# A quarter of the field pairs of a DLRM tower computed with the batch on partitions and summed on VectorE

### Which function is being tuned?

```python
e = jnp.stack([tbl_0[ids[:, 0]], tbl_1[ids[:, 1]], ..., tbl_31[ids[:, 31]]], axis=1)  # 2048 x 32 x 64
# for every pair i < j of the 32 fields (496 pairs), with its own 64 x 64 matrix:
p = e[:, ids_x, :]
q = e[:, ids_y, :]
pw = jnp.einsum('bpi,pij->bpj', p, w)
z = jnp.einsum('bpj,bpj->bp', pw, q)                 # 2048 x 496
h = jnp.concatenate([z, dense_ctx], axis=1)          # 2048 x 512
h = jnp.maximum(h @ W_top1 + b_top1, 0.0)            # 512 x 512
h = jnp.maximum(h @ W_top2 + b_top2, 0.0)            # 512 x 256
y = h @ W_top3                                       # 2048 x 1
```

### What does the change do?

Of the 124 units of a tile, 32 are replaced. The 92 that stay ("columns") are computed as before, in another order. The pairs of the others form eight "crosses" of a twin s with a group g of four twins, and each cross is computed for each of the four blocks of 128 batch rows: vT of the twin is the stationary side, the weights of the group (64 x 512) the moving side, so that the projection (128 x 1024, two matmuls) has the batch on partitions. VectorE multiplies it with the gathered rows as they are and sums each run of 64 products with tensor_reduce into z_x (128 x 16). After the last cross of a tile TensorE transposes z_x, and ScalarE copies it into the fourth bank of z_sb. The gathered rows are kept in a ring of three groups of four twins, where it was a ring of eight twins; the rows of a group stay until its last cross is multiplied. z_sb has one copy where it had two. The crosses are spread over the list of units from the first unit of twin 8 on; the sum of a cross comes one unit after its multiply.

```diff
-TB = 512
-TILES = BATCH // TB
-BLOCKS = TB // P
+TILE_BLOCKS = [4, 4, 4, 4]
+TILES = len(TILE_BLOCKS)
+BLOCKS = max(TILE_BLOCKS)
+TB = BLOCKS * P
+FIRST_BLOCK = [sum(TILE_BLOCKS[:t]) for t in range(TILES)]
 TWINS = FIELDS // 2
-LONES = TWINS // 4
+GROUP = 4
+GROUPS = TWINS // GROUP
+GROUP_COLS = GROUP * P
+
+CROSS = {2: [15, 14], 1: [15, 14, 13], 0: [11, 10, 9]}
+PER_CROSS = 4 * GROUP
+CROSSES = [(s, g) for g in sorted(CROSS, reverse=True) for s in CROSS[g]]
 
 
 def pair_row(i, j):
     return i * (2 * FIELDS - i - 1) // 2 + j - i - 1
...
+def column_units():
+
+
+    def keep(a, m):
+        return m not in CROSS.get(a // GROUP, []) or m // GROUP == a // GROUP
+
+    out = []
+    for a in range(TWINS - 1, GROUP - 1, -1):
+        out += [("twin", a, m) for m in range(TWINS - 1, a, -1) if keep(a, m)]
+        if a % GROUP == 0:
+            out.append(("lone", a // GROUP, None))
+    low = range(GROUP - 1, -1, -1)
+    across = [("twin", a, m) for m in range(TWINS - 1, GROUP - 1, -1) for a in low if keep(a, m)]
+    out += across[:8] + [("lone", 0, None)] + across[8:]
+    return out + [("twin", a, m) for m in low for a in low if a < m]
+
+
+COLUMN_UNITS = column_units()
...
+def needs(unit):
+
+    kind, a, m = unit[:3]
+    if kind == "twin":
+        return {a, m}
+    if kind == "lone":
+        return set(range(GROUP * a, GROUP * a + GROUP))
+    return {a}
+
+
+def tile_units(blocks):
+
+
+    start = {g: min(n for n, u in enumerate(COLUMN_UNITS) if u[0] == "twin" and u[1] == GROUP * g)
+             for g in CROSS}
+    queue = [("cross", s, g, blk) for s, g in CROSSES for blk in range(blocks)]
+    out, credit = [], 0.0
+    for n, u in enumerate(COLUMN_UNITS):
+        out.append(u + (None,))
+        if queue and n >= start[queue[0][2]]:
+            credit += len(queue) / max(COLUMNS - VISIT - n, 1)
+            if credit >= 1:
+                out.append(queue.pop(0))
+                credit -= 1
+    return out + queue
+
+
+UNITS = [tile_units(b) for b in TILE_BLOCKS]
+UNIT0 = [sum(len(u) for u in UNITS[:t]) for t in range(TILES + 1)]
+CROSS0 = [sum(len(CROSSES) * b for b in TILE_BLOCKS[:t]) for t in range(TILES + 1)]
...
+GROUP_RING, PROJ_RING, PROD_RING, CROSS_RING = 3, 3, 8, 2
+SUM_LAG = 1
+LEAD = 6
...
+    mid = [(t, unit_of_column(t, n)) for t in range(TILES) for n in range(1, COLUMNS, VISIT)]
+    end = [(t, unit_of_column(t, n)) for t in range(TILES) for n in range(3, COLUMNS, VISIT)]
+
+    def place(t, u):
+        return UNIT0[t] + u
+
+    for t in range(1, TILES):
+        limit = None
+        for k in range(TWINS - 1, -1, -1):
+            m = TWINS - 1 - k
+            first = min(u for u, x in enumerate(UNITS[t]) if turned_for(x) > k)
+            latest = place(t, first) - LEAD
+            spots = [s for s in mid if place(*s) <= latest and s not in after and (limit is None or s < limit)]
+            spot = spots[-1]
+            assert place(*spot) >= last_use(t - 1, m), (t, k, spot, last_use(t - 1, m), UNIT0[t])
+            after[spot] = ("T", t, k)
+            limit = spot
...
+            lone = {h for h in range(GROUPS) if ("T", t, TWINS - 1 - GROUP * h) in out and ("L", t, h) not in out
+                    and place(t, u) >= lone_before(t, h) + SUM_LAG or x[:2] == ("lone", h)}
+            out += [("L", t, h) for h in sorted(lone) if ("L", t, h) not in out]
             out.append(("U", t, u))
-            if u % VISIT < VISIT - 1:
+            while waiting and place(*waiting[0]) + SUM_LAG <= place(t, u):
+                out.append(("S", *waiting.pop(0)))
+            if x[0] == "cross":
+                waiting.append((t, u))
                 continue
-            v = u // VISIT
-            if t:
-                out += [("T", t, k) for k in range(EARLY, TWINS) if turn_visit[k] == v]
-                out += [("M", t - 1, n) for n in range(MLP) if free[n] == v]
-            if t < TILES - 1 and v >= VISITS - EARLY:
-                out.append(("T", t + 1, v - (VISITS - EARLY)))
-            for n in (2 * v - 2, 2 * v - 1):
-                if n >= 0:
-                    out.append(("R", t, n))
+            if (t, u) in after:
+                out.append(after[t, u])
+            if (t, u) in items:
+                out.append(items[t, u])
...
+        rows = sb("rows", [P, GROUP_RING, BLOCKS, GROUP_COLS])
...
+        prod_x = sb("prod_x", [P, CROSS_RING, 2 * GROUP_COLS])
+        z_x = sb("z_x", [P, BLOCKS, P])
...
+                    m = TWINS - 1 - k
+                    landed, _, turn = rows_use(t, k)
+                    if turn >= GROUP_RING:
+
+                        old_t, old_g = (turn - GROUP_RING) // GROUPS, GROUPS - 1 - (turn - GROUP_RING) % GROUPS
+                        pool.wait_ge(s_turn, (turn - GROUP_RING) * GROUP + k % GROUP + 1)
+                        if k % GROUP == 0 and old_g in CROSS:
+                            pool.wait_ge(s_prod, last_cross(old_t, old_g) + 1)
+                    for blk in range(TILE_BLOCKS[t]):
                         for half in range(2):
-                            field = 2 * (TWINS - 1 - k) + half
-                            at = blk * FIELDS + field
+                            field = 2 * m + half
+                            at = (m % GROUP * 2 + half) * EMBED
                             pool.indirect_dma_start(
-                                rows[:, k % GATHER_RING, blk, half * EMBED:(half + 1) * EMBED], None,
-                                tables[field],
-                                bass.IndirectOffsetOnAxis(ap=ids_sb[:, t, at:at + 1], axis=0),
-                            ).then_inc(s_rows[k % GATHER_RING], 16)
+                                rows[:, turn % GROUP_RING, blk, at:at + EMBED], None, tables[field],
+                                bass.IndirectOffsetOnAxis(
+                                    ap=ids_sb[:, FIRST_BLOCK[t] + blk, field:field + 1], axis=0),
+                            ).then_inc(landed, 16)
...
+            def flip(t):
+                act.wait_ge(s_flip, t + 1)
+                wait(act, s_tower, (t - 1) * MLP + H1 // P)
+                act.activation(z_sb[:, CROSS_BANK, 0:width(t)], desk_ps[:, 0:width(t)], ACT.Copy).then_inc(s_flat, 1)
...
+                kind, a, m, _ = UNITS[t][u]
+                U, n = UNIT0[t] + u, nth(t, u)
                 dve.wait_ge(s_proj, U + 1)
 
...
+            def multiply_cross(t, u):
+                _, s, g, blk = UNITS[t][u]
+                U, n = UNIT0[t] + u, nth(t, u)
+
+                dve.wait_ge(s_vt, t * TWINS + TWINS - GROUP * g)
+                dve.wait_ge(s_proj, U + 1)
+                wait(dve, s_sum, n - CROSS_RING + 1)
+                target = rows[:, group_slot(t, g), blk:blk + 1, :].to_broadcast([P, 2, GROUP_COLS])
+                dve.tensor_tensor(prod_x[:, n % CROSS_RING, :].rearrange("p (n c) -> p n c", n=2),
+                                  proj[U % PROJ_RING][:, :, :], target, ALU.mult).then_inc(s_prod, 1)
+
+            def sum_cross(t, u):
+                _, s, g, blk = UNITS[t][u]
+                n = nth(t, u)
+                dve.wait_ge(s_prod, UNIT0[t] + u + 1)
+
+                wait(dve, s_flip, t)
+                at = CROSSES.index((s, g)) * PER_CROSS
+                dve.tensor_reduce(z_x[:, blk, at:at + PER_CROSS],
+                                  prod_x[:, n % CROSS_RING, :].rearrange("p (n c) -> p n c", c=EMBED),
+                                  AX.X, ALU.add).then_inc(s_sum, 1)
+
             for kind, t, n in EVENTS:
-                if kind == "U":
+                if kind == "S":
+                    sum_cross(t, n)
+                elif kind == "U" and UNITS[t][n][0] == "cross":
+                    multiply_cross(t, n)
+                elif kind == "U":
                     multiply(t, n)
...
             def project(t, u):
-                kind, a, m = UNIT_LIST[u]
-                U = t * UNITS + u
+                x = UNITS[t][u]
+                kind, a, m, blk = x
+                U = UNIT0[t] + u
                 wait(pe, s_prod, U - PROJ_RING + 1)
+                pe.wait_ge(s_vt, t * TWINS + max(TWINS - k for k in needs(x)))
                 into = proj[U % PROJ_RING]
-                if kind == "twin":
-                    if m == TWINS - 1:
-                        pe.wait_ge(s_vt, t * TWINS + TWINS - a)
-                        if t == 0:
-                            pe.wait_ge(s_w[W_GROUP[a]], 16)
-                    x = w_at(a, m)
-                    pe.matmul(into[:, 0, :], lhsT=w_sb[0:EMBED, x, :], rhs=vT[0:EMBED, a, :], start=True, stop=True)
-                    pe.matmul(into[:, 1, :], lhsT=w_sb[EMBED:P, x, :], rhs=vT[EMBED:P, a, :],
-                              start=True, stop=True).then_inc(s_proj, 1)
+                if t == 0:
+                    pe.wait_ge(*(s_wlone, 16) if kind == "lone" else (s_w[w_group(x)], 16))
+                if kind == "lone":
+                    for n in range(2):
+                        b = 4 * a + 2 * n
```

(162 more changed lines are left out.)

150 lines of the change are left out of this document (78 added, 72 removed).

### Where does the old version spend its time?

One profiled execution on the slowest core, in us unless ns is written; L12 is line 12 of the kernel. 1 busy time (PEld: TensorE's weight loads), 2 busy tenths in 40 slices (PEclk: granted clock), 3 DMA queues, 4 the chain that ended last, 5 costly groups with the idle time before them and its releaser, 6 DMA issues.

```text
span 885.8 us, 11091 instructions
## 1 busy us (share of the span) xinstructions
PE 837.1 (95%) x4544; PEld 300.2 (34%) x4544; DVE 574.6 (65%) x499; ACT 113.9 (13%) x185; POOL 484.3 (55%) x518
## 2 busy tenths in 40 slices
PE   0379999999999999999999999999999999999988
PEld 0123333333333333333333333333333333333323
DVE  0145788787766656788766565788776656678850
ACT  0011001001212001001031012001131011000111
POOL 6777777777777777735777774333777700000000
PEclk9988999999999999999999999999999999999999
DMA  8311311111111111100111110000111100000000
GB/s 330 99 27 28 97 27 28 26 27 28 28 26 27 28 29 26 27 12 20 25 27 27 27 28 19 13 13 13 26 27 27 27 4 1 1 1 1 1 0 1
DMA packets 18466, 27.62 MB, mean 31 GB/s; under 512 B 8864, under 2 KB 9136, under 8 KB 17776
## 3 DMA queue, kind: packets, MB, share of 16 engines
q0 software_dynamic: 16384, 16.81, 9.7%
q1 hardware_dynamic: 1312, 8.53, 2.5%
q10 hardware_dynamic: 720, 1.58, 0.5%
HBM read 26.87 MB, written 0.01 MB: 30 GB/s over the span
## 4 chain that ended last, share of the span: by engine, by line
PE 91%; POOL 6%; issue 2%; DMA 0%; ACT 0%
PE proj L354 48%; PE z_ps L375 25%; PE desk_ps L388 6%; POOL rows L201 6%; PE desk_ps L339 4%; PE proj L362 3%; PE desk_ps L395 3%; PE proj L388 1%; PE proj L355 1%; PE proj L395 0%; DMA rows<-tbl,ids_sb 0%; ACT z_sb L291 0%; PE desk_ps L401 0%; DMA ids_sb<-ids 0%; ACT h_sb L277 0%
## 5 line engine op out<-in xcount | busy, mean ns | idle before, releaser
L324 DVE TENSOR_TENSOR prod<-proj,vT 128x1024 f32<-128x1024 f32 x480 | 555.6, 1216 | 266.8 <-PE proj L355 266.6
L201 POOL DMA_INDIRECT rows<-tbl,ids_sb x512 | 483.6, 945 | 225.0 <-issue 152.1
L354 PE MATMUL proj<-vT,w_sb 64*128 64x512 f32 x960 | 454.7, 611 | 3.6 <-issue 2.2
L355 PE MATMUL proj<-vT,w_sb 64*128 64x512 f32 x960 | 454.8, 611 | 0.0
L354 PEld LDWEIGHTS proj<-vT,w_sb 64*128 64x128 f32 x960 | 169.6, 188 | 274.1 <-issue 139.6
L375 PE MATMUL z_ps<-prod,sel 128*32 128x512 f32 x1984 | 239.6, 601 | 0.0
L355 PEld LDWEIGHTS proj<-vT,w_sb 64*128 64x128 f32 x960 | 169.6, 188 | 0.0
L256 ACT ACTIVATE vT<-desk_ps 128x512 f32<-128x512 f32 x64 | 38.2, 598 | 477.1 <-PE desk_ps L339 477.1
L375 PEld LDWEIGHTS z_ps<-prod,sel 128*32 128x32 f32 x1984 | 52.3, 109 | 139.0 <-issue 90.7
L339 PE MATMUL desk_ps<-ident,rows 128*128 128x128 f32 x256 | 44.0, 297 | 39.2 <-DMA rows<-tbl,ids_sb 39.1
L339 PEld LDWEIGHTS desk_ps<-ident,rows 128*128 128x128 f32 x256 | 28.3, 146 | 88.8 <-issue 88.8
(11 more groups left out here) (22 smaller groups left out, 53.5 us busy)
## 6 DMA issues: line engine op xcount, KB each, us to landing
rows<-tbl,ids_sb POOLq DMA_INDIRECT x512, 2.4
w_sb<-w_twin SPq DMA_DIRECT2D x1, 1920.0 KB, 13.0
w_sb<-w_twin SPq DMA_DIRECT2D x1, 1856.0 KB, 22.1
w_sb<-w_twin SPq DMA_DIRECT2D x1, 1600.0 KB, 16.9
w_sb<-w_twin SPq DMA_DIRECT2D x1, 1344.0 KB, 8.6
w_sb<-w ACTq DMA_DIRECT2D x1, 1024.0 KB
w_sb<-w_twin SPq DMA_DIRECT2D x1, 960.0 KB, 4.8
w_sb<-w ACTq DMA_DIRECT2D x1, 512.0 KB
```

The source lines that it names most:

```text
L201: pool.indirect_dma_start(rows[:, k % GATHER_RING, blk, half * EMBED:(half + 1) * EMBED], None, tables[field], bass.IndirectOffsetOnAxis(a ...
L324: dve.tensor_tensor(prod[:, U % PROD_RING, :, :], proj[U % PROJ_RING][:, :, :], target, ALU.mult).then_inc(s_prod, 1)
L354: pe.matmul(into[:, 0, :], lhsT=w_sb[0:EMBED, x, :], rhs=vT[0:EMBED, a, :], start=True, stop=True)
L355: pe.matmul(into[:, 1, :], lhsT=w_sb[EMBED:P, x, :], rhs=vT[EMBED:P, a, :], start=True, stop=True).then_inc(s_proj, 1)
```

### How fast was the old version?

| | before |
|---|---|
| time, median of 3 (lowest to highest) | 887.62 us (885.94 to 887.77) |
| profiled execution, its own time | 887.6 us |
| its span in the trace | 885.8 us |
| PE busy | 837.1 us, 95% |
| weight loads (PEld) busy | 300.2 us, 34% |
| VectorE (DVE) busy | 574.6 us, 65% |
| GpSimd (POOL) busy | 484.3 us, 55% |
| ScalarE (ACT) busy | 113.9 us, 13% |
| PE's share of the chain of waits that ended last | 91% |

### What did the forecast say?

It took TensorE to lead in each later tile's first 40 columns, VectorE in the last 52 and in the first tile after the gathers. 228 + 3 x 212 + 36 = 900, less 5: 895 us, range 855 to 918.

### Did it help?

The kernel now needs 3.4% more time.

| | before | after |
|---|---|---|
| time, median | 887.50 us (885.94 to 887.77) | 918.06 us (916.81 to 918.30) |
| span of the profiled execution | 885.8 us | 916.4 us |
| PE busy | 837.1 us | 815.6 us |
| VectorE busy | 574.6 us | 713.3 us |
| GpSimd busy | 484.3 us | 484.0 us |

The kernel is slower: ratio 1.0345, 95% interval 1.0327 to 1.0363. The last line of the table says where. The first tile is 17.7 us longer, the three later ones take 210.0 us each instead of 206.1, 206.2 and 204.4, and the tail (last column to the end) takes 31.0 instead of 31.4 us: 17.7 + 3.9 + 3.8 + 5.6 - 0.4 = 30.6 us, the difference of the spans. The mean granted clock of TensorE is 0.990 in both profiles, so the clock is not the difference.

The account below looks back on a forecast made before the run.

Parts of the forecast that it names:

- two engines with room in their totals: Whole kernel: VectorE goes from 575 to 720 us, PE to about 778; the totals would fit, their distribution does not.
- the second half of a tile: Last 52 columns of a tile: VectorE needs 2.17 us a column, PE 1.74, so VectorE sets 113 us.
- the tensor_reduce of 128x1024: Sums on VectorE: 1.13 us each, 145 us for 128, taken from a same-shape multiply at 1.16 us.
- a later tile 210 us: Each tile after the first: 210 us, where 124 units at 1.64 us took 203 to 207.
- The step that failed: the first tile: First tile: gathers hold it until about 72 us, then VectorE needs 72 x 2.17 = 156 us: 228, as before.
- Two us a tile for buffers that don't bridge a tower step: Later tiles: three projection buffers do not bridge a tower step, some 2 us a tile, making 212 us each.
- A tail of 36: End of the kernel, after the tiles: 36 us.
- Five us off for a reduce that reads no PSUM: VectorE's sums: 5 us less in all because the reduce reads no PSUM, from 900 to 895 us.
- A step that held by luck: Within a tile: sums spread over columns 16 to 88, at 32 per 72 columns, 0.444 a column.
- 97 and 113 us: Parts of a later tile: first 40 columns, led by PE, about 97 us; last 52, VectorE's, 113 us.
- the tower's 24 us a tile: Tower work in each tile: about 24 us, which with the turns lets PE lead in the first 40 columns only.

### Why the forecast had the side right and the size wrong

**Main cause.** VectorE has to do 128 sums of 1.13 us, and they fall where it has no room. With every sum cut to 4 of its 64 products the changed kernel took 862.5 us instead of 918.1, so their length costs 55.6 us. What the change saves otherwise is what that run shows against before, 887.5 - 862.5 = 25 us, less than half of the 62.7 us by which PE's reductions shrank. 55.6 - 25 = 30.6 us, which is the slowdown. Nearly all of the 55.6 us lie where VectorE has hardly a gap: 12.8 to 13.6 us in the second half of each of the three later tiles, and 12.2 us in the first tile, of them 11.0 behind its ninth sum.

**What was right.** The forecast said that two engines with room in their totals (PE about 780 us, VectorE 720) would not fit stretch by stretch, and named the stretch: the second half of a tile. VectorE was busy for 109.07 of 110 us there. It took the tensor_reduce of 128x1024 for 1.13 us; the trace has one instruction every 1.13 us and 154.3 us for 128. It gave a later tile 210 us, and all three took 210.0. The Trainium skill, "VectorE: DVE Perf Modes", section "The perf-mode tier table (the rule you actually need)", gives tensor_reduce its 1x form alone, in each column of its table, and a float32 tensor_tensor the same. By that rule the sum isn't faster than the float32 multiply, and the trace agrees, 1205 ns beside 1213. Nor do gathers slow it: behind the last gather, at 749 us, the sum has a median of 1204 ns, and of 1206 ns in the first 300 us. The Trainium skill, "SBUF — State Buffer", section "Who interferes with whom", says that on this chip tensor_reduce never contends with GpSimd. The two medians agree.

**The step that failed: the first tile.** The forecast let gathers hold it up until 72 us and VectorE for 156 us more, 228 us, "as before". It took 255.5 us, 17.7 more than before. Two things were wrong. First the start: TensorE's busy share and clock up to 80 us were read as an end of the gathers' hold at 72 us. But a gather, of 0.945 us, follows the one before every 1.25 us:

```profile
40.52 0.94 POOL L351 DMA_INDIRECT rows<-tbl,ids_sb  x1 [0.30 <-issue]
41.77 0.95 POOL L351 DMA_INDIRECT rows<-tbl,ids_sb  x1 [0.30 <-issue]
```

So the eight gathers of a twin take 10 us, the eighth twin, which the first cross needs, was turned at 84.2 us, and the first cross was multiplied at 91.6 us, not at 72. From there the tile took 164 us and not 156. Second, the comparison: this late start hit both kernels, but what follows it did not. From 92 us on the kernel before was 146 us of full PE, the changed one 163.5 us in which VectorE was busy for 155.5. The forecast called its 228 us "as before", but the first tile of before ended at 237.8 us. With all sums short that tile ended at 243.2 us: 12.3 of the 17.7 us are the length of the sums, 5.4 are not. And VectorE set the pace only in its second part: up to 142 us, with the first eight sums of each tile short, its work was 40.0 us where it was 46.4, and the ninth sum came at 142.0 us all the same.

**The terms, added up.** First tile 255 instead of 228: 27 us too little. Two us a tile for buffers that don't bridge a tower step: a tile took 210.0 us without them, 6 too much. A tail of 36 that was 31: 5 too much. Five us off for a reduce that reads no PSUM: no run shows this term, the time from start to start is 1.13 us for both kinds, 5 too little. 895 + 27 - 6 - 5 + 5 = 916, the measured span.

**A step that held by luck.** The forecast had the crosses spread evenly over columns 16 to 88, at 0.44 a column. In truth 8 of the 32 stand in the first 40 columns and 24 in the last 52. It gave these two parts 97 and 113 us; in tile 1 they took 94.6 and 115.4 us (255.5 to 350.1 to 465.5), two misses that cancel in the 210. Nor do the rows that it names give the tower's 24 us a tile: (53.4 + 25.8) / 4 is 19.8, and TensorE spent 22.2 us on it, from start to start. A run with the crosses truly even, and the same amounts of everything, took 909.8 us.

**The reading after the result that fell.** It seemed that the second half had about 17 us of free PE a tile. It had less: with short sums it could shrink from 103.4 to 90.6 us only, by 12.8. And not much of that can be used. Tower steps of 7.4 us moved there whole cost 6.8 us, since a step and the reductions behind it keep PE from projecting for 5.5 us and three projection buffers feed VectorE for less; it stood still for 3.31 us. Cut into single matmuls, and at other columns, they cost 4.0, and the kernel took 907.9 us. When 61 us of reduction work were put back on PE, with zeros, the time rose by 39.8 us. So neither engine is simply the limit: the time answered to VectorE's added work (128 sums shortened by 1.0 us each, 128 us, gave 55.6) and to PE's (39.8 of 61), in the same kernel.

**What stays open.** Why the change without the length of its sums gains 25 and not some 60 us isn't settled. In that run a later tile gained 10 us of the 15.4 us that its share of the reductions weighs. Counted from the start of one matmul to the start of the next, the reductions of a tile took 42.1 us there for 57.1 before, but its projections 113.9 for 109.6, and the turning of z_x 0.6. The projections of crosses aren't slower than the others (236 and 238 ns a record), so crosses as such don't cost TensorE more; which wait makes the projections longer is open. The first tile ended at 243.2 us, 5.4 later than before, although it had as many reductions less to do. The columns that crosses replaced were work for the time in which the first gathers ran: VectorE had begun 25 units by 92 us before and 20 in the changed kernel, and TensorE waited for rows for 3.9 us between 60 and 92 us before and for 8.3 us after. That may be the cause in the first tile; no run isolated it.

### What carries over to other kernels?

Work moved from a full engine to a half idle one is priced per stretch, by asking which engine is full where the work will stand, and the first stretch of a kernel needs this as much as the steady one. A high busy share doesn't say that an engine sets the pace: VectorE, busy for 46.4 of 50 us, lost 6.4 us of its work and nothing moved. Idle time of an engine behind a ring of three buffers isn't a store: it takes pieces shorter than what the buffers hold, and even these in part. The pitch of an instruction (start to start) is the price, not its duration: 1.25 us where a gather reads 0.945, 1.13 where a multiply reads 1.21.

### What did the hardware show unexpectedly?

A float32 tensor_reduce of 128x1024 from SBUF costs VectorE as much as a tensor_tensor of that size that reads PSUM: 1.13 us from start to start for both. Cut to 128x64 it reads 208 ns. The granted clock of TensorE was 0.74 between 60 and 80 us and 0.91 between 80 and 100, means over stretches with both of its levels (1.2 and 2.4 GHz, 0.5 and 1.00), where PE was busy for 13.6 and 15.5 of 20 us; before, with 15.4 and 19.9 us busy, it was 0.83 and 1.00.
